# A decoder layer on one core: column sums of the cross-attention keys, four products of ones or two sums on GpSimd and one product

## The edit

The four chunks of a batch are added on GpSimd, two by two and then the two halves, at the ends of steps 22 and 24 of its queue (T = 16). The halves go into the space of `cT_s`, the sums into that of `wp_s`, both read for the last time before. TensorE then has one product of ones per batch, on the sum.

```diff
+        gw_half = cT_s.rearrange("p b c n -> p (b c n)")[:, 0:2 * GW].rearrange("p (c n) -> p c n", c=2)
+        gw_sum = wp_s.rearrange("p c n -> p (c n)")[:, 0:B * GW].rearrange("p (b n) -> p b n", b=B)
...
+            def key_chunks(n):
+
+                if n == 0:
+                    pool.wait_ge(s["g_out"], B)
+                    pool.wait_ge(s["wp_out"], B)
+                if some(n):
+                    pool.wait_ge(s["gp_set"], n)
+                pool.tensor_tensor(gw_half, gw[:, n, 0:2, :], gw[:, n, 2:4, :], ALU.add).then_inc(s["gp_half"], 1)
+                pool.wait_ge(s["gp_half"], n + 1)
+                pool.tensor_tensor(gw_sum[:, n, :], gw_half[:, 0, :], gw_half[:, 1, :], ALU.add)\
+                    .then_inc(s["gp_set"], 1)
+
             def a_step(i):
...
                 if has(i, 2):
                     q_rope(i - 2)
+                if i in (T + 6, T + 8):
+                    key_chunks((i - (T + 6)) // 2)
...
             def key_sums():
 
                 pe.wait_ge(s["kvt_set"], 1)
-                pe.wait_ge(s["wp_out"], B)
+                pe.wait_ge(s["gp_set"], B)
                 for n in range(B):
-                    for c in range(DC):
-                        last = pe.matmul(psX[:, n * GW:(n + 1) * GW], ones[:, :], gw[:, n, c, :],
-                                         start=c == 0, stop=c == DC - 1)
-                    last.then_inc(s["gc_mm"], 1)
+                    pe.matmul(psX[:, n * GW:(n + 1) * GW], ones[:, :], gw_sum[:, n, :], start=True, stop=True)\
+                        .then_inc(s["gc_mm"], 1)
```

More of the change, by code:

```diff
@@ L165, in decoder_kernel @@
             ksum_mm ksb_set y_out_a y_out_d kvt_mm kvt_set M_mm mh_set ml_set
-            G_mm g_out wp_out gc_mm gc_set
+            G_mm g_out wp_out gp_half gp_set gc_mm gc_set
             r_amax r_sc r_scl r_inv r_u r_q rT_mm rq_set rdiag rsb_mm rsb_set
```

## The computation

```python
x = x + attn(layernorm(x), Wq, Wk, Wv, Wo)      # rotated q and k, relu, linear attention
x = x + xattn(ctx_1024, layernorm(x), W_a, W_p, V_p)
x = x + ffn(layernorm(x), rhs)                  # int8-quantised product

def xattn(q, c_t, W_a, W_p, V_p):
    hid = tanh(einsum('btc,pc->btp', c_t, W_p))
    p_t = Sq * sigmoid(einsum('btp,op->bto', hid, V_p))
    window = clip(int(p_t) - 2 + arange(4), 0, Sq - 1)
    qw = take_along_axis(q[:, None], window[..., None], axis=2)
    scores = einsum('btwq,cq,btc->btw', qw, W_a, c_t)
    gauss = exp(-(window - p_t) ** 2 / 2)
    return einsum('btw,btwq->btq', softmax(scores) * gauss, qw)
```

## Baseline

| | before |
|---|---|
| time, median of 3 runs | 545.44 us (545.16 to 545.65) |
| the profiled execution: time, span | 545.75 us, 543.9 us |
| TensorE busy | 525.2 us, 97% |
| VectorE busy | 454.1 us, 83% |
| GpSimd busy | 418.1 us, 77% |
| ScalarE busy | 290.5 us, 53% |

### Profiler output for the unedited kernel

The page is one execution under the profiler, slowest core; times in us unless marked ns, Lnnn a source line. Parts: engine busy times, 40 slices in busy tenths (PEclk is TensorE's granted clock), DMA queues, the critical chain, the costliest instruction groups (busy, mean ns, idle before and its releaser), DMA issues. The chain is left out here.

```text
span 543.9 us, 9483 instructions
## 1 busy us (share of the span) xinstructions
PE 525.2 (97%) x2624; PEld 424.4 (78%) x2624; DVE 454.1 (83%) x1092; ACT 290.5 (53%) x683; POOL 418.1 (77%) x521
## 2 busy tenths in 40 slices
PE   8999999999999999999998989999999999999964
PEld 6788888888878888888876678888888888888731
DVE  6998988888788778888877489999999999999880
ACT  7334333343553433334234446777777777777793
POOL 3788887885677858788666355799999999998686
PEclk9999999999999999999999999999999999999985
DMA  7246122135121212112010012122222222222112
GB/s 270 83 137 213 39 78 65 52 117 197 47 70 56 61 39 78 63 55 78 20 39 1 20 40 59 52 80 79 73 78 76 77 78 79 78 77 77 59 60 77
DMA packets 24207, 41.89 MB, mean 77 GB/s; under 512 B 4025, under 2 KB 4409, under 8 KB 24155
## 3 DMA queue, kind: packets, MB, share of 16 engines
q1 hardware_dynamic: 24155, 41.30, 23.5%
HBM read 32.90 MB, written 8.39 MB: 76 GB/s over the span
## 5 line engine op out<-in xcount | busy, mean ns | idle before, releaser
L1138 PE MATMUL bank<-wqh,R 128*128 128x512 f32 x384 | 131.6, 404 | 0.0
L1138 PE MATMUL bank<-wkh,R 128*128 128x512 f32 x384 | 130.2, 400 | 1.0 <-DVE wkl L750 1.0
L1138 PE MATMUL bank<-R 128*128 128x512 f32 (+1 forms) x480 | 121.1, 393 | 3.1 <-DVE R L750 3.1
L1138 PEld LDWEIGHTS bank<-R 128*128 128x128 f32 (+1 forms) x480 | 89.9, 188 | 24.3 <-DVE R L750 3.7
L1138 PEld LDWEIGHTS bank<-wkh,R 128*128 128x128 f32 x384 | 72.2, 188 | 18.1 <-POOL R L336 1.2
L1138 PEld LDWEIGHTS bank<-wqh,R 128*128 128x128 f32 x384 | 72.4, 188 | 17.0 <-issue 0.5
L336 POOL TENSOR_TENSOR R<-yo,R 128x512 fp32r<-128x512 f32 x32 | 41.6, 1299 | 56.5 <-ACT R L447 56.5
L447 ACT ACTIVATE R<-yo 128x512 fp32r<-128x512 f32 x32 | 20.2, 632 | 116.1 <-PE bank L1138 114.9
L1138 PE MATMUL bank<-wkl,R 128*128 128x512 f32 x192 | 75.9, 396 | 0.0
L1138 PE MATMUL bank<-wql,R 128*128 128x512 f32 x192 | 75.9, 395 | 0.0
L326 POOL TENSOR_TENSOR F<-F 128x256 f32<-128x256 f32 x64 | 58.2, 910 | 7.8 <-DVE F L788 5.9
(11 more groups left out here) (124 smaller groups left out, 1042.9 us busy)
## 6 DMA issues: line engine op xcount, KB each, us to landing
xin<-in_x SPq DMA_DIRECT2D x64, 256.0 KB, 2.7
yo<-in_x_T SPq DMA_DIRECT2D x32, 256.0 KB, 2.8
out<-yo SPq DMA_DIRECT2D x32, 256.0 KB, 2.0
q_x<-in_wk SPq DMA_DIRECT2D x4, 256.0 KB, 4.2
q_x<-in_wq SPq DMA_DIRECT2D x4, 256.0 KB, 5.3
q_x<-in_rhs_T SPq DMA_DIRECT2D x1, 1024.0 KB, 5.8
q_x<-in_wa_T SPq DMA_DIRECT2D x1, 1024.0 KB, 8.0
wv_s<-in_wv SPq DMA_DIRECT2D x1, 1024.0 KB, 5.4
```

The lines of the kernel that those rows point to most:

```text
L1138: last = pe.matmul(ps, a(c), m(c), start=opens and c == 0 and k == 0, stop=closes and c == n - 1 and k == 2)
```

## On the chip

Run time stayed within half a per cent, down by 0.37%.

The kernel after takes 543.61 us (median of 10 runs, 543.13 to 544.80), the kernel before in the same set of runs 545.53 us. The ratio is 0.9963, with a 95% interval of 0.9949 to 0.9977: faster by 1.9 us of 545.5.

What follows compares the result with a forecast made beforehand. The prediction took TensorE to set the pace near the end of the first stage: 545.44 us less 1.95 us for passes removed plus 0.3 us for stalls gives 543.8 us, with a range of 543.2 to 544.9 us.

Steps and rivals of the forecast that it cites:

- The step that TensorE sets the pace there: Near the first stage's end TensorE is busy 10.00 of 10.00 us, so work taken from its queue should come off the end.
- The twelve passes: Key sums on TensorE: 16 passes in 2.64 us, about 0.16 us each; cutting to 4 passes gives back about 1.95 us.
- The step that the work behind the key sums keeps up: VectorE's centring of the keys can begin some 1.5 us earlier, leaving about 1 us margin before TensorE's product queued behind it.
- The term of 0.3 us for a stall of TensorE: GpSimd's sums take 1.6 us against 1.34 us idle; low part about 0.3 us late, TensorE stalls 0.1 to 0.2 us, twice.
- The way to the other side: GpSimd's sums meet VectorE's SBUF traffic, 3 us a batch; TensorE stalls 1.5 us twice, about 546.6 us; slower by over 0.2%: 0.05.

## Afterwards

### Why the prediction was right

The main cause: TensorE has no idle time in the first stage (busy 252.00 of 252.00 us from 10 to 262 us before), and the change takes 12 of the 16 passes of the key sums (the products of ones that add up the key columns) out of its queue. That is 1.85 us where it stands, and all of it reaches the end: from the key sums to a score product (of the keys with the normalised x) 240 us later the kernel takes 239.20 us instead of 241.07 us. With only this part of the change (one product of ones per batch, on one chunk, no sums on GpSimd) the kernel took 543.84 us, with the whole change 543.61 us, before it 545.5 to 545.6 us.

- The step that TensorE sets the pace there, so that its queue counts one for one: right. Running the products of ones twice, 16 passes more, made the kernel 2.5 us slower (548.12 us), and the 12 passes fewer made it 1.9 us faster.
- The twelve passes were taken as 1.95 us; they were 1.85 us. The prediction divided the 2.64 us of the whole group by its 16 records (about 0.16 us each; 2.64 less its 0.65 us for four passes would even be 1.99 us). But the span of a group reaches to the modelled end of its last pass, 0.29 us behind the start of the next product (266.24 + 2.64 against 268.59 us). What 12 passes fewer took off the distance between the neighbours, (2.58 - 0.73) / 12, gives the pass as 0.154 us. The trace of before held the same number: the 16 passes start from 266.243 to 268.564 us, 15 steps of 0.155 us.
- The step that the work behind the key sums keeps up: right. VectorE's centring of the keys moved from 273.84 to 272.95 us, in an execution that ran 0.7 us late until then, so by about 1.6 us, and still ended 1.2 us before TensorE wrote the bank of the sums again. The prediction had left it about 1 us.
- The term of 0.3 us for a stall of TensorE, 0.1 to 0.2 us twice, because GpSimd's sums would delay the low part of the next transposed tile (the remainder of a split in two, which TensorE's product for k reads): this is the term that was off, it is zero. It did not follow from the prediction's own rows either, which put the end of the low part about 0.25 us ahead of the weight load that needs it: 0.3 us late leaves less than 0.1 us of stall. With the sums kept and TensorE's eight products put back, the kernel took 545.49 us, ratio to before 1.0006, and the steps of TensorE around the sums stayed 8.35 us apart. The sums took 0.98 and 0.51 us instead of 1.0 and 0.55 us, and an instruction on GpSimd starts some 0.05 us before the record of the one ahead ends (203.63 + 0.51 against 204.09 us), so the low part came 0.14 us late and not 0.3 us (203.25 us before, 204.09 us after in an execution 0.70 us late). The weight load that needs it had 0.24 us to spare before and has 0.10 us now.
- The way to the other side, GpSimd's sums slowed to 3 us a batch by VectorE's traffic in SBUF, with a stall of 1.5 us each and a time of 546.6 us: it did not come about, but the stall that such a length brings was well sized. With the sums run twice, about 3.2 us a batch, TensorE lost 1.45 us in each of the two steps and the kernel took 546.83 us.

The two errors of size, 0.1 us of gain too much and 0.3 us of stall that never came, go opposite ways: forecast was a gain of 1.65 us, by the traces it is 1.87 us (545.53 - 1.87 = 543.66 us), by the times 1.92 us. That the 543.8 us forecast came within 0.2 us of the 543.61 us measured is owed in part to that.

That the sums cost GpSimd only 1.5 us fits what VectorE does beside them. In the timeline of VectorE after, from 200.8 to 206.2 us:

```profile
200.80 1.22 DVE L864 SCALAR_TENSOR_TENSOR ksb<-F,ksb 128x512 f32<-128x512 f32 x1
201.94 0.74 DVE L791 SCALAR_TENSOR_TENSOR bank<-wsum,st,bank 128x512 f32<-128x512 f32 x1
...
202.72 0.75 DVE L802 SCALAR_TENSOR_TENSOR F<-bank,st,rope_s 128x512 f32<-128x512 f32 x1
203.38 0.74 DVE L804 SCALAR_TENSOR_TENSOR F<-bank,st,rope_s 128x512 f32<-128x512 f32 x1
204.04 0.75 DVE L791 SCALAR_TENSOR_TENSOR bank<-wsum,st,bank 128x512 f32<-128x512 f32 x1
204.83 0.75 DVE L802 SCALAR_TENSOR_TENSOR F<-bank,st,rope_s 128x512 f32<-128x512 f32 x1
205.49 0.74 DVE L804 SCALAR_TENSOR_TENSOR F<-bank,st,rope_s 128x512 f32<-128x512 f32 x1
```

GpSimd's sum of 256 elements at 201.43 us met VectorE's addition of two tensors in SBUF (L864) and took 1.18 us; the one at 205.34 us ran beside instructions that read a bank of PSUM (L802, L804) and took 0.75 us. Over the whole trace of after it is the same: of the 128 sums of 256 elements on these two lines, the 50 that took 1.17 us or more all overlapped L864 or the like instruction L856 by at least 0.58 us, and of the other 78, at 0.72 to 0.75 us, 73 overlapped neither. VectorE pays too: L864 took 0.68 to 0.69 us the four times that GpSimd was idle beside it, and 1.21 us or more the 28 times that a GpSimd instruction overlapped it. The new sums, from 202.57 to 204.14 us, ran beside instructions that read PSUM; what they would take beside L864 no run shows. The Trainium skill, GPSIMD Engine Reference, section Specifications, says that GpSimd shares its SBUF interfaces with VectorE and contends with VectorE's instructions that have two SBUF inputs; the trace agrees, 1.18 against 0.75 us. The same page, section Elementwise — side-by-side cycle accounting, gives about 2.6 cycles an element, which at the 1.2 GHz of its Specifications makes an estimate of 0.79 us for the 364 elements and 0.39 us for the 182. The trace has 0.97 and 0.51 us, 0.1 to 0.2 us above that.

### What to carry to other kernels

Here TensorE was busy without a gap, and the work moved off it paid one for one, in passes of 0.15 us, because the engine that took the work had its idle time in the very place where the work was put: 1.34 us idle and 0.24 us to spare behind it, for sums of 1.52 us. Expect the same elsewhere only where both hold. Measure that room from the end of the last thing it must deliver to the instruction that needs it, step by step: here a second 1.6 us of GpSimd's time in the same place cost 1.45 us per batch, although the engine was busy for only 78% of the span. Size passes taken out of a pipelined group by the spacing of their starts (0.155 us here), not by the span of the group divided by their number (0.165 us), which counts the length of the last pass whole.

### What the runs showed that was not expected

The two profiled spans differ by 1.9 us, as the times do, but two differences that the key sums do not make add up to nearly nothing in it. In the kernel after the first products came later: the first product of ones with the weights started at 10.08 instead of 9.37 us, and at the key sums TensorE was still 0.69 us behind. Its end was 0.65 us shorter: from the score product late in the second stage to the last sum on GpSimd it was 540.11 - 507.08 = 33.03 us before and 538.28 - 505.90 = 32.38 us after. The change edits neither place, and the kernel with GpSimd's sums and the old products, whose product for k of step 22 started at 196.72 us against 196.67 us before and 197.36 us after, shows that the sums do not delay the start. The windows of 520 to 530 us, first before, then after, then of the kernel with GpSimd's sums and the old products (the granted clock is the third number from the end):

```profile
520.00:530.00 10.00, 6.26 (x31) 3.02 (x30) 8.34 (x30) 8.91 (x21) 8.27 (x12) 0.84 0.22 80
```

```profile
520.00:530.00 10.00, 5.87 (x31) 2.77 (x31) 7.36 (x26) 9.02 (x18) 8.63 (x11) 1.00 0.22 80
```

```profile
520.00:530.00 10.00, 6.06 (x34) 2.91 (x32) 8.37 (x30) 9.10 (x21) 8.25 (x12) 1.00 0.21 79
```

TensorE is busy for about 6 of 10 us there, as the last tiles run out, and its granted clock falls from 1.00 (2.4 GHz) to 0.50 (1.2 GHz): in the execution of before inside this window (0.50 all through the next 10 us), in the two others behind it (means of 0.54 and 0.57 in the next 10 us). The kernel with the old products has the work of before on TensorE and still the shorter end, 539.47 - 507.12 = 32.35 us. So the moment of the fall varies between executions that have the same work there, and the one in which it came early had the end that is some 0.65 us longer, a third of what the change brings. That the clock is the cause is not shown, with one execution of each; but a difference of that size is better read from a stretch that leaves out both ends.
